# Load, statistics and first query projection in one block; the second core's normalised rows by tile on two engines

### Which function is being tuned?

```python
x = x + _L0_attn_ref(_layernorm(x, axis=-1), L0_attn_Wq, L0_attn_Wk, L0_attn_Wv, L0_attn_Wo, L0_attn_rel_emb)
x = x + _L0_xattn_ref(_layernorm(x, axis=-1), ctx_1024, ctx_1024)   # queries are the normalised rows
x = x + _L0_ffn_ref(...)    # mixture of experts
x = x + _L1_attn_ref(...)   # memory layer
x = x + _L1_xattn_ref(...)  # attention with a mask
x = x + _L1_ffn_ref(...)    # half of the tokens through a feed-forward layer
```

### What does the change do?

`start_block` and `project_block` become one block. Statistics, mean and 1/deviation are taken in five parts, of 8, 8, 16, 16 and 16 tiles, and the chunks of a part are normalised between the statistics of later parts. Of each chunk VectorE normalises two tiles, ScalarE one and GpSimd one, into three buffers instead of two. ScalarE keeps the queries once, as `qt`; GpSimd copies that to `qi`, and writes the ones of `v2` at the end. The block clears two DRAM buffers, not three. In the second core, GpSimd normalises the even tiles and VectorE the odd ones, one each at every other tile step; ScalarE's copy of the turned chunk comes one step later in its order; ScalarE's queue clears the third DRAM buffer at the start and the fourth at step 9. The diff is cut: the old `project_block`, which the kernel above shows, is only named.

```diff
@@ -174,21 +174,27 @@
     v.scalar_tensor_tensor(var, sq, 0.25, var, ALU.mult, ALU.add).then_inc(s_var, 1)
 
 
-def start_block(nc, g, io):
+def start_block(nc, g, io, wq):
+    parts = ((0, 8), (8, 16), (16, 32), (32, 48), (48, 64))
+    part_of = [p for p, (first, end) in enumerate(parts) for _ in range(first, end, PER_CHUNK)]
     with ExitStack() as stack:
         m = Mem(nc, stack, "start", g)
         pieces = 8
+        per = TILES // pieces
         half, sq, var = (m.sb(n, [PARTS, TILES]) for n in ("half", "sq", "var"))
-        s_const, s_stat = m.sem("constants_in"), m.sem("stats_done")
+        w = m.sb("w", [PARTS, D])
+        xn = m.sb("xn", [PARTS, 3, CTOK])
+        p_t, p_q = (m.ps(n, [PARTS, 2, CTOK]) for n in ("p_t", "p_q"))
+        s_const, s_w, s_stat, s_set = (m.sem(n) for n in (
+            "constants_in", "weights_in", "stats_done", "constants_set"))
         s_x = [m.sem(f"x_in{n}") for n in range(pieces)]
-        s_v, s_var, s_root = m.sem("vector_step"), m.sem("variance"), m.sem("root")
-        per = TILES // pieces
+        s_v, s_var, s_root, s_rstd = (m.sem(n) for n in ("vector_step", "variance", "root", "rstd_ready"))
+        s_xn, s_xn_act, s_xn_pool = (m.sem(n) for n in ("xn_ready", "xn_third", "xn_fourth"))
+        s_tr, s_src, s_proj, s_qt, s_qi = (m.sem(n) for n in (
+            "transposed", "source_kept", "queries_done", "queries_kept", "queries_by_place"))
+        lean = m.sb("lean", [PARTS, TILES])
+        s_lean = m.sem("lean_ready")
         with nc.Block() as block:
             @block.sync
             def _(sp):
@@ -198,29 +204,155 @@
                                  io["x"][:, q * per:(q + 1) * per, :]).then_inc(s_x[q], 16)
                     if q == 0:
                         sp.dma_start(g.const[:], io["const"]).then_inc(s_const, 16)
-                for q in range(pieces):
-                    sp.wait_ge(s_x[q], 16)
-
-            @block.scalar
-            def _(act):
-                act.wait_ge(s_var, 1)
-                nc.scalar.activation(half[:], var[:], ACT.Sqrt).then_inc(s_root, 1)
+                    if q == 1:
+                        sp.dma_start(w[:], io[wq]).then_inc(s_w, 16)
+                sp.wait_ge(s_set, 1)
+                for rows in g.xs_dram[:2]:
+                    sp.dma_start(
+                        rows.rearrange("(p r) d -> p r d", p=PARTS),
+                        bc(g.zero[:].rearrange("p (o d) -> p o d", o=1), PARTS, BLOCKS, D)
+                        ).then_inc(g.s_cleared, 16)
+
+            @block.gpsimd
+            def _(pool):
+                nc.gpsimd.memset(g.zero[:], 0.0).then_inc(s_set, 1)
+                def normed(n):
+                    if n < CHUNKS:
+                        pool.wait_ge(s_rstd, part_of[n] + 1)
+                        need(pool, s_tr, n - 2)
+                        t = n * PER_CHUNK + 3
+                        nc.gpsimd.tensor_scalar(
+                            xn[:, n % 3, 3 * D:], g.x[:, t, :], g.mean[:, t:t + 1],
+                            g.rstd[:, t:t + 1], ALU.subtract, ALU.mult).then_inc(s_xn_pool, 1)
+                normed(0)
+                normed(1)
+                for n in range(CHUNKS):
+                    normed(n + 2)
+                    pool.wait_ge(s_qt, n + 1)
+                    nc.gpsimd.tensor_copy(
+                        g.qi[:, :, n * CSEQ:(n + 1) * CSEQ].rearrange("p i b -> p b i"),
+                        g.qt[:, n * CTOK:(n + 1) * CTOK].rearrange("p (b i) -> p b i", i=SEQ)
+                        ).then_inc(s_qi, 1)
+                nc.gpsimd.memset(g.v2[:, :, :, :, DH], 1.0).then_inc(s_set, 1)
 
             @block.vector
             def _(dve):
                 v = nc.vector
-                for q in range(pieces):
-                    dve.wait_ge(s_x[q], 16)
-                    for t in range(q * per, (q + 1) * per):
+
+                def stats(p):
+                    for t in range(*parts[p]):
+                        if t % per == 0:
+                            dve.wait_ge(s_x[t // per], 16)
                         v.bn_stats(g.stat[:, t, :], g.x[:, t, :]).then_inc(s_stat, 1)
-                dve.wait_ge(s_stat, TILES)
-                moments(v, dve, g, half, sq, var, s_v, s_var)
+
+                def variance(p):
+                    dve.wait_ge(s_stat, parts[p][1])
+                    moments(v, dve, g, half, sq, var, s_v, s_var, slice(*parts[p]), 6 * p)
+
+                def inverse(p):
+                    part = slice(*parts[p])
+                    dve.wait_ge(s_root, p + 1)
+                    v.reciprocal(g.rstd[:, part], half[:, part]).then_inc(s_rstd, 1)
+                    dve.wait_ge(s_rstd, p + 1)
+                    v.scalar_tensor_tensor(lean[:, part], g.mean[:, part], -1.0, g.rstd[:, part],
+                                           ALU.mult, ALU.mult).then_inc(s_lean, 1)
+
+                def normed(first, end):
+                    for n in range(first, end):
+                        need(dve, s_tr, n - 2)
+                        for u in range(2):
+                            t = n * PER_CHUNK + u
+                            v.tensor_scalar(xn[:, n % 3, u * D:(u + 1) * D], g.x[:, t, :], g.mean[:, t:t + 1],
+                                            g.rstd[:, t:t + 1], ALU.subtract, ALU.mult).then_inc(s_xn, 1)
+                stats(0)
+                variance(0)
+                stats(1)
+                inverse(0)
+                normed(0, 2)
+                variance(1)
+                stats(2)
+                inverse(1)
+                normed(2, 4)
+                variance(2)
+                stats(3)
+                inverse(2)
+                normed(4, 6)
+                variance(3)
+                normed(6, 8)
+                stats(4)
+                inverse(3)
+                normed(8, 10)
+                variance(4)
+                normed(10, 12)
+                inverse(4)
+                normed(12, CHUNKS)
                 dve.wait_ge(s_const, 16)
-                v.memset(g.zero[:], 0.0).then_inc(s_stat, 1)
-                v.tensor_copy(g.neg[:], g.const[:, C_NEG:C_NEG + 128]).then_inc(s_stat, 1)
-                v.tensor_copy(g.delta[:], g.const[:, C_DELTA:C_DELTA + 32]).then_inc(s_stat, 1)
-                dve.wait_ge(s_root, 1)
-                v.reciprocal(g.rstd[:], half[:]).then_inc(s_v, 1)
+                v.tensor_copy(g.neg[:], g.const[:, C_NEG:C_NEG + 128]).then_inc(s_set, 1)
+                v.tensor_copy(g.delta[:], g.const[:, C_DELTA:C_DELTA + 32]).then_inc(s_set, 1)
+
+            @block.scalar
+            def _(act):
+                def root(p):
+                    part = slice(*parts[p])
+                    act.wait_ge(s_var, p + 1)
+                    nc.scalar.activation(half[:, part], var[:, part], ACT.Sqrt).then_inc(s_root, 1)
+
+                def normed(n):
+                    if n < CHUNKS:
+                        act.wait_ge(s_lean, part_of[n] + 1)
+                        need(act, s_tr, n - 2)
+                        t = n * PER_CHUNK + 2
+                        nc.scalar.activation(xn[:, n % 3, 2 * D:3 * D], g.x[:, t, :], ACT.Identity,
+                                             bias=lean[:, t:t + 1], scale=g.rstd[:, t:t + 1]
+                                             ).then_inc(s_xn_act, 1)
+
+                def source(n):
+                    if n < CHUNKS:
+                        act.wait_ge(s_tr, n + 1)
+                        nc.scalar.copy(g.kt[:, n * CTOK:(n + 1) * CTOK], p_t[:, n % 2, :]).then_inc(s_src, 1)
+
+                def queries(first, end):
+                    for n in range(first, end):
+                        normed(n + 2)
+                        source(n + 1)
+                        act.wait_ge(s_proj, n + 1)
+                        nc.scalar.copy(g.qt[:, n * CTOK:(n + 1) * CTOK], p_q[:, n % 2, :]).then_inc(s_qt, 1)
+                root(0)
+                normed(0)
+                normed(1)
+                root(1)
+                source(0)
+                queries(0, 1)
+                root(2)
+                queries(1, 4)
+                root(3)
+                queries(4, 8)
+                root(4)
+                queries(8, CHUNKS)
+
+            @block.tensor
+            def _(pe):
+                pe.wait_ge(s_const, 16)
+
+                def turn(n):
+                    if n < CHUNKS:
+                        pe.wait_ge(s_xn, 2 * (n + 1))
+                        pe.wait_ge(s_xn_act, n + 1)
+                        pe.wait_ge(s_xn_pool, n + 1)
+                        need(pe, s_src, n - 1)
+                        for u in range(PER_CHUNK):
+                            last = nc.tensor.transpose(p_t[:, n % 2, u * D:(u + 1) * D],
+                                                       xn[:, n % 3, u * D:(u + 1) * D],
+                                                       g.const[:, C_ID:C_ID + 128])
+                        last.then_inc(s_tr, 1)
+                turn(0)
```

(59 more changed lines are left out.)

### Where does the old version spend its time?

How to read it: one execution, slowest core, us unless ns; L and a number is a source line. 1 busy time by engine, 2 the same in 40 slices (tenths; PEclk the granted TensorE clock), 3 DMA queues, 4 the chain that set the end, 5 groups by cost and what they waited for, 6 DMA issues and landing times. The chain is left out here.

```text
span 1629.8 us, 45326 instructions
## 1 busy us (share of the span) xinstructions
PE 1470.1 (90%) x16501; PEld 1146.6 (70%) x16502; DVE 1065.8 (65%) x2833; ACT 1032.4 (63%) x2057; POOL 596.6 (37%) x633
## 2 busy tenths in 40 slices
PE   3899959999789998999999689999989999997998
PEld 2688837777667776778888556667654788885776
DVE  6333338888757776754447589988745667666863
ACT  3532359899577876537777556677736666664584
POOL 0000013333277774477777665511100343332000
PEclk9999969999979999779999789999999999999999
DMA  7599977777431111425556410000012222112011
GB/s 244 133 237 239 242 199 211 214 200 205 125 102 47 51 39 32 155 78 165 159 166 165 115 37 27 27 1 1 1 43 61 70 61 60 58 59 68 1 40 65
DMA packets 187955, 171.08 MB, mean 105 GB/s; under 512 B 22321, under 2 KB 172337, under 8 KB 185265
## 3 DMA queue, kind: packets, MB, share of 16 engines
q1 hardware_dynamic: 174496, 149.94, 33.0%
q0 software_dynamic: 8192, 16.79, 3.5%
q10 hardware_dynamic: 5136, 2.62, 0.6%
HBM read 88.02 MB, written 67.11 MB: 95 GB/s over the span
## 5 line engine op out<-in xcount | busy, mean ns | idle before, releaser
L781 POOL TENSOR_TENSOR core_spread<-core_top,g_delta 128x512 bf16<-128x512 bf16 x192 | 200.2, 1043 | 335.0 <-DVE core_top L858 284.2
L845 DVE TRANSPOSE_TENSOR_REDUCE core_top<-core_p_s 128x32 bf16<-128x1024 f32 x192 | 240.0, 1250 | 114.7 <-PE core_p_s L1004 112.0
L905 ACT ACTIVATE core_prob<-core_p_s 128x1024 f32<-128x1024 f32 x192 | 196.6, 1024 | 110.5 <-PE core_p_s L972 106.0
L1004 PEld LDWEIGHTS core_p_s<-core_qm,core_kst 64*128 64x128 f32 x3072 | 193.9, 194 | 78.6 <-issue 76.6
L1004 PE MATMUL core_p_s<-core_qm,core_kst 64*128 64x128 f32 x3072 | 230.9, 292 | 8.3 <-ACT core_qm L934 5.8
L1022 PE MATMUL core_p_o<-core_vb,core_prob 128*64 128x36 f32 x6144 | 217.0, 227 | 11.0 <-DVE core_on L878 10.3
L1022 PEld LDWEIGHTS core_p_o<-core_vb,core_prob 128*64 128x64 f32 x6144 | 195.7, 138 | 37.3 <-issue 14.4
L922 ACT ACTIVATE core_kst<-attn_kt,g_const 128x256 f32 (+1 forms) x384 | 162.8, 497 | 12.4 <-PEq L529 12.1
L1254 POOL DMA_INDIRECT rows_to_experts<-moe_xn,experts_index x128 | 124.1, 969 | 62.2 <-issue 38.7
L1075 POOL DMA_INDIRECT experts_yg<-rows_of_experts,experts_index x128 | 124.8, 975 | 38.5 <-issue 37.0
L571 PEld LDWEIGHTS bias_p_b<-place_qi,bias_rel 128*64 128x64 f32 x2048 | 113.1, 138 | 17.3 <-ACT bias_keep L600 8.7
(11 more groups left out here) (286 smaller groups left out, 2780.1 us busy)
## 6 DMA issues: line engine op xcount, KB each, us to landing
bias_scratch<-bias_keep SPq DMA_DIRECT2D x64, 512.0 KB, 7.2
core_bt<-bias_scratch SPq DMA_DIRECT2D x64, 512.0 KB, 5.0
core_vb<-attn_v SPq DMA_DIRECT2D x384, 36.0 KB, 1.9
moe_xb<-rows_to_experts SPq DMA_DIRECT2D x80, 128.0 KB
rows_of_experts<-experts_yb SPq DMA_DIRECT2D x80, 128.0 KB, 1.9
depths_mask<-in_mask SPq DMA_DIRECT2D x64, 128.0 KB
rows_to_experts<-g_zero SPq DMA_DIRECT2D x3, 2560.0 KB, 19.4
g_x<-in_x SPq DMA_DIRECT2D x8, 512.0 KB, 6.6
```

The lines of the kernel that those rows point to most:

```text
L781: nc.gpsimd.tensor_tensor(spread[:, par, :, :], bc(top2[:, par, :].rearrange("p (n o) -> p n o", o=1), PARTS, 16, 32), bc(g.delta[:].rearr ...
L845: v.tensor_reduce(top[:, par, :], p_s[:, slot, :, :].rearrange("p g (n c) -> p (g n) c", c=32), AX.X, ALU.max, apply_transpose=True).then_ ...
L905: nc.scalar.activation(prob[:, par, :, :, :, :, :].rearrange("p g b h r i -> p (g b h r i)"), p_s[:, ph % SLOTS, :, :].rearrange("p g c -> ...
L1004: last = mm(p_s[:, slot, half, at:at + 2 * SEQ], kst[rows, gs, 2 * sub + b, jh, :], qm[rows, gs, 2 * sub + b, :], start=not mask and at == ...
```

### How long did it take before?

| what | value |
|---|---|
| median of three runs | 1628.97 us |
| the profiled execution's own time | 1631.57 us |
| its span in the profile | 1629.8 us |
| mean granted TensorE clock, share of full speed | 0.954 |
| PE (TensorE matmul) busy | 1470.1 us, 90% |
| PEld (TensorE weight load) busy | 1146.6 us, 70% |
| DVE (VectorE) busy | 1065.8 us, 65% |
| ACT (ScalarE) busy | 1032.4 us, 63% |
| POOL (GpSimd) busy | 596.6 us, 37% |

### What was predicted before the run?

Bounds: TensorE's wait for all statistics in the opening, and GpSimd's normalising before the second core's scores. Opening 10 us, second core's start 3 and shorter GpSimd blocks 1 sum to 14 us: 1615 us, range 1607 to 1624.

### Faster or slower?

The kernel now needs 1.6% more time.

The changed kernel takes 1657.34 us (median of 8 runs, 1649.66 to 1658.52) against 1629.66 us (median of 8 runs, 1627.48 to 1635.57). The ratio is 1.0157, with a 95% interval of 1.0137 to 1.0176: slower by 1.6%. The profiled execution took 1656.8 us with a span of 1655.0 us. TensorE's matmuls were busy for 1480.3 us against 1470.1, with the same number of instructions and a lower mean granted clock (0.944 against 0.954 of full speed). The rest of the 25 us lies in how the engines wait.

The account below looks back on a forecast made before the run.

Parts of the forecast that it names:

- The step that failed: Second core, later steps: left unchanged by the forecast, apart from 1 us gained from shorter blocks of GpSimd.
- The 1 us from GpSimd: Second core, later steps: shorter blocks of GpSimd were to save 1 us.
- The opening: Opening block: projection runs beside the statistics, so the block ends near 46.5 us instead of 56.5, a gain of 10 us.
- VectorE's statistics and small steps: Opening: 12.5 us of statistics, 8.6 us for 32 tiles and 9 us of small steps put the last four chunks behind about 34 us.
- The mis-sized term: Opening, behind about 34 us: the last four chunks were to need 8 us at TensorE's pace.
- GpSimd's work of 1.82 us a chunk: Opening: `qi` copy of 1.04 us plus tile of 0.78 us, called close under TensorE's pace of 1.72 us a chunk.
- The end: End of the opening block: 4 us for the query copy, GpSimd's `qi` copy and the ones.
- The second core's start: Second core's start: VectorE taking half of GpSimd's first four tiles saves 1.6 us, ScalarE's earlier key copies about 1.5: 3 us.
- The rival that was named: Opening: a strided `qi` copy of 3 us on GpSimd would give about 1640 us in all; chance of slower 0.06.

### Why was the prediction wrong?

The prediction was 1615 us, 14 us faster; the kernel became 28 us slower. The main cause is one step of it: that the second core's later steps stay as they were and gain 1 us from shorter operations of GpSimd. They lost 25.5 us instead (from the core's first scores to the first product of the router behind it 225.6 us, before 200.1).

- **The step that failed: when a tile is written was not set against when it is read.** The second core works in steps, one tile each. The change splits the tiles of a chunk between GpSimd and VectorE and lets both write tile k+10 at step k. TensorE transposes the chunk whose first tile is k+7 at step k, so it needs that chunk's last tile, k+10, which VectorE writes at the end of the very same step k, behind all its other work on that step, which begins with TensorE's scores. TensorE's matmuls kept their order (in one step the operand of the next product was ready at 551.17 us, and the product began at 554.50 us, behind the transposes), so it stands there until VectorE is through: 1.84 us in each of the ten chunks between 480 and 620 us, 25.6 us in 14 chunks in all. Before the change, where GpSimd began a chunk three steps ahead, there was no such wait. With VectorE's odd tiles written two steps earlier and nothing else changed, the stretch fell to 197.7 us and the kernel from 1657.3 to 1625.6 us, ratio to before 0.9963 (0.9947 to 0.9979). That is the cause shown; putting back ScalarE's copy of the transposed chunk alone left 1657.5 us.
- **How long the tile takes was not the main cause.** VectorE's tile lasted 0.80 us in the changed kernel and also in the one with the odd tiles early, where it cost nothing that shows. The same operation took 0.34 us in the opening before the change, where GpSimd did nothing. In the timeline of one step it ended 0.08 us after GpSimd's spread operation, which had begun before it (553.93 and 553.85 us). Where the tile was late, this lengthened the wait, by an estimated 0.5 us of the 1.8 (0.80 less 0.34). That part was not tried by itself. The Trainium skill says on its page "SBUF — State Buffer", section "Who interferes with whom", that VectorE in a mode with two ports, which a `tensor_scalar` like this one can enter, contends with GpSimd, and that whoever issues first has the shared ports for the whole instruction while the other blocks. The two end times agree with that. Beside GpSimd's own normalising the trace shows no such wait: VectorE's first four tiles of the second core took 0.28 to 0.40 us each (443.45 to 445.47 us) while GpSimd's tiles ran (443.49 to 447.53 us).
- **The 1 us from GpSimd: right in kind, too small.** TensorE's waits for GpSimd's spread operation fell from 5.5 to 1.4 us in this stretch. The waits at the transposes hid that.
- **The opening: right in kind, half in size.** Forecast were 10 us, measured 5.2 (first bias product at 53.7 us, before 58.9). VectorE's statistics and small steps were done at 33.8 us, as forecast (about 34). The mis-sized term is what TensorE still had to do from there: four chunks in 8 us were forecast, and six chunks were left, which took 13.4 us (34.24 to 47.59). From the sixth chunk on, two chunks took 4.2 to 4.4 us, because GpSimd normalised a chunk's tile only behind its copy of the queries of an earlier chunk, which waits for their product. The forecast compared GpSimd's work of 1.82 us a chunk with TensorE's 1.72 and called it close under the pace, though it is above it; the wait for the product was left out, and the 8 us for four chunks are more than 1.72 us each gives (6.9). With GpSimd's tile one chunk further ahead the last transposes came 3.2 us earlier. The end was forecast rightly: from TensorE's last product to the end of the block it took 3.6 us (47.59 to 51.14) where 4 were forecast.
- **The second core's start: right.** Forecast 3 us. From the first step of its statistics to the first scores it was 10.8 us before (445.68 to 456.44) and 8.1 us after (440.10 to 448.17), 2.7 us less. Of these, 1.4 us lie ahead of the first transposes (forecast 1.6, by VectorE's share of the tiles) and 1.3 us behind them (forecast 1.5, by ScalarE's order). With ScalarE's copy put back alone the second part was gone.
- **A term left out: the clear moved to step 9.** While it ran, the loads of the core's values took longer to land. With the core's normalising as before, the stretch took 204.2 us with this clear and 199.6 us with the clear in the opening: 4 to 5 us. With the odd tiles written early, TensorE stood 2.9 us once for these loads. In the changed kernel itself TensorE had no such wait, so the clear is no part that shows of its 28 us.
- **The rival that was named did not come.** The slower case was a copy of the queries of 3 us on GpSimd; it took 1.07 us, against an estimate of 1.04. GpSimd did set the opening's pace, but by the order of its work. The loss came from the other half of the change, where the forecast looked only at its start.

Up to the second core's first scores the changed kernel was 8.3 us ahead; then it lost 25.5 us; and 7.9 us more after the first router product (981.2 us to the end, before 973.3), in code that the change doesn't touch. Of these last, 6.3 us lie in two stretches with a lower granted clock for the same instructions, below; the trace does not show what decides them.

### What carries over to other kernels?

When work is moved between engines that run step by step, write down for each piece at which step it is written, behind which waits, and at which step an in-order queue reads it; a share of busy time doesn't tell. A piece that is written at the end of the step that reads it turns a pipeline into a chain. Two steps of lead removed the wait here, with the same buffers. A transfer that is moved is priced by what else loads at its new place.

### What did the runs show of the hardware?

The same instructions ran at different granted clocks from one execution to another. Between the last attention product and the depths block's first output product, before the change and after it (busy time of each engine, granted clock, DMA share, GB/s):

```profile
1492.30:1512.50 20.20, 12.16 (x47) 6.88 (x44) 16.77 (x93) 9.79 (x14) 0.00 (x0) 0.83 0.29 105
```

```profile
1514.80:1537.80 23.00, 14.95 (x48) 8.31 (x45) 18.41 (x104) 9.87 (x14) 0.00 (x0) 0.63 0.25 93
```

In the second, TensorE's clock fell to the lower of its two levels, 1.2 GHz, earlier in the gap of the last attention steps: the granted clock was 0.50 from 1517 us on, just ahead of the output projection, and in the first it was 1.00 until 1498 us, behind it. Eight matmuls of the output projection took 2.07 us there and 1.16 us in the first, and eight of the first layer 6.10 us and 4.50 us:

```profile
1494.55 1.16 PE L1041 MATMUL core_p_y<-core_w,core_ot 128*128 128x128 f32 x8 [0.72 <-ACT core_ot L944]
...
1504.32 4.50 PE L2012 MATMUL mod_p_h<-mod_xt,depths_w 128*128 128x512 f32 x8
```

```profile
1517.28 2.07 PE L1101 MATMUL core_p_y<-core_w,core_ot 128*128 128x128 f32 x8 [0.72 <-ACT core_ot L1004]
...
1527.97 6.10 PE L2073 MATMUL mod_p_h<-mod_xt,depths_w 128*128 128x512 f32 x8
```

What TensorE did just before was the same in both: its last waits up to the output projection were 1.19, 0.68 and 0.72 us. The router's stretch shows the same two forms, 68.9 us at 0.75 and 72.4 us at 0.69. With VectorE's odd tiles early, the profile had the quick form of both (973.3 us from the first router product to the end); with the core's normalising as before the end took 980.9 us, and with the merged opening alone 980.8. The 19 runs of the kernel before that stand beside four of the experiments went from 1628.94 us at a granted clock of 0.957 to 1637.52 us at 0.948. That this spread lies in the same two stretches is likely but not shown, as only one execution of it was profiled; in any case a single run doesn't tell differences of 8 us.
